# First edge stage of a graph network on one core: products of four tiles per bank up to four banks ahead, target scores one chunk ahead, rows returned by quarters, loops written out

## The diff under test

- The programs of all five engines for this stage are written out batch by batch, without loops.
- TensorE forms the products of four tiles (U = 4) in one bank of `psA` and signals once; it may be four banks ahead of the additions. VectorE adds four tiles per step, in eight steps of a chunk instead of portions of two or three tiles; the one-hots stand ahead of the first step.
- TensorE turns the target scores of batch n + 1 (`turned`) within chunk n, ScalarE builds the one-hots for them earlier, and fetches their input on its own queue.
- A quarter of the rows goes back to GpSimd as soon as its products are formed; index lists are loaded two batches ahead into a ring of six.
- The four clears of `sums1`, which the second layer uses, stand after batches 7, 15, 23 and 31 in SyncE's program instead of at its end.

```diff
-index = sb("index0", [P, R, B0], I32)
+RI = 6
+J = B0 // U
+index = sb("index0", [P, RI, B0], I32)
...
-        def load(n, g, r):
-            sp.wait_ge(s_batch, n + 1)
...
+        def indices(n):
+            if n >= RI:
+                sp.wait_ge(s_rows[n % R], 16 * B0 * ((n - RI) // R + 1))
+            sp.dma_start(index[:, n % RI, :], a["src_batches"][n:n + 1, :, :].rearrange("b p t -> (b p) t")).then_inc(s_index[n % RI], 16)
+        def limbs(n):
+            r = n % R
+            if n >= R:
+                sp.wait_ge(s_turned, pieces * (n - R + 1))
+            for k in range(B0):
+                if k % U == 0:
+                    firsts = windows(sp, n * B0 + k)
+                sp.dma_start(er[:, r, k, :], limbs0[bass.ds(firsts[k % U], P), :]).then_inc(s_erw[r], 16)
+        def flags(n):
+            r = n % R
+            if n >= R:
+                sp.wait_ge(s_msg, 4 * (n - R + 1))
+                sp.dma_start(marks[h * B0:(h + 1) * B0, r, :], edge_marks[n * B0:(n + 1) * B0, :]).then_inc(s_marks[r], 16)
+            sp.dma_start(rowm[:, r, :], tile_marks[n:n + 1, :]).then_inc(s_rowm[r], 16)
...
-        with sp.Fori(1, BATCHES // R) as g:
-            for r in range(R):
-                load(R * g + r, g, r)
-        for k in range(COPIES):
-            sp.dma_start(sums1[k].rearrange("(t p) c -> p t c", p=P), K[:, CZ:CEND].unsqueeze(1).to_broadcast([P, NPAD // P, W1])).then_inc(s_clear, 16)
+        for n in range(2):
+            indices(n)
+        for n in range(BATCHES):
+            if n + 2 < BATCHES:
+                indices(n + 2)
+            limbs(n)
+            flags(n)
+            if n % 8 == 7 and n // 8 < COPIES:
+                sp.dma_start(sums1[n // 8].rearrange("(t p) c -> p t c", p=P), K[:, CZ:CEND].unsqueeze(1).to_broadcast([P, NPAD // P, W1])).then_inc(s_clear, 16)
...
+        for n in range(BATCHES):
+            r = n % R
+            pool.wait_ge(s_index[n % RI], 16 * (n // RI) + 16)
+            for k in range(tail_tiles if n == last else B0):
+                if k % PIECE == 0:
+                    if n >= R:
+                        pool.wait_ge(s_sum, (n - R) * J + (k + PIECE) // U)
+                    pool.nop(nofuse=True)
                 nc.gpsimd.indirect_dma_start(
                     out=rows[:, r, k, :], out_offset=None, in_=table0[:, :],
-                    in_offset=bass.IndirectOffsetOnAxis(ap=index[:, r, k:k + 1], axis=0)).then_inc(s_rows[r], 16)
+                    in_offset=bass.IndirectOffsetOnAxis(ap=index[:, n % RI, k:k + 1], axis=0)).then_inc(s_rows[r], 16)
...
+        def fetch(n, q):
+            act.dma_start(relB[q], rel_f[n * B0 + q * PIECE:n * B0 + (q + 1) * PIECE, :].rearrange("t e -> (t e)").unsqueeze(0).to_broadcast([P, PIECE * P])).then_inc(s_rel[q], 16)
+        def one_hotsT(n, q):
+            act.wait_ge(s_rel[q], 16 * n + 16)
+            if n * pieces + q > 1:
+                act.wait_ge(s_turned, n * pieces + (q - 1))
+            nc.scalar.activation(relB[q], relB[q], ACT.Abs, bias=K[:, CN:CN + 1]).then_inc(s_abs, 1)
+            act.wait_ge(s_abs, n * pieces + (q + 1))
+            nc.scalar.activation(hotT[:, q % 2, :, :].rearrange("p t e -> p (t e)"), relB[q], ACT.Relu, bias=K[:, C1:C1 + 1], scale=-1.0).then_inc(s_hotT, 1)
...
+        def two(n, first):
+            if n < BATCHES:
+                for q in (first, first + 1):
+                    one_hotsT(n, q)
+                if n + 1 < BATCHES:
+                    act.wait_ge(s_hotT, n * pieces + (first + 2))
+                    for q in (first, first + 1):
+                        fetch(n + 1, q)
...
+        for q in range(pieces):
+            fetch(0, q)
+        two(0, 0)
+        two(0, 2)
+        two(1, 0)
...
+            two(n + 1, 2)
+            two(n + 2, 0)
...
-                between(2 * q, 2 * q + 2)
+            between(0)
 
...
-            between(8, 10)
...
+            between(1)
...
             nc.vector.tensor_tensor(weight[:, :], weight[:, :], whole[:, :], ALU.mult).then_inc(s_alpha, 1)
-            between(22, 25)
+            between(7)
...
                 nc.vector.tensor_tensor(own, own, alpha.unsqueeze(3).to_broadcast([P, part, H, F]), ALU.mult).then_inc(s_msg, 1)
-                between(25 + 2 * q, min(27 + 2 * q, B0))
...
+        def add(n, j):
+            if n < 0 or (n == last and j * U >= tail_tiles):
+                return
+            firsts = windows(dve, n * B0 + j * U)
+            if j == 0:
+                node = ACC[:, 0, bass.ds(firsts[0], 1)]
+                link(nc.vector.tensor_scalar(node, node, fadeC[:, n % 2:n % 2 + 1], None, ALU.mult))
+            dve.wait_ge(s_sum, n * J + (j + 1))
+            for u in range(U):
+                own = ACC[:, 0, bass.ds(firsts[u], P)]
+                nc.vector.tensor_tensor(own, own, psA[:, j % 4, u * P:(u + 1) * P], ALU.add).then_inc(s_free, 1)
+                dve.wait_ge(s_free, n * B0 + (j * U + u + 1))
+        for n in range(BATCHES):
+            chunk(n, lambda j: add(n - 1, j))
+        for j in range(J):
+            add(last, j)
...
+        def turned(n, q):
+            if n >= BATCHES:
+                return
+            r = n % R
+            if q == 0:
+                pe.wait_ge(s_erw[r], 16 * B0 * (n // R) + 16 * B0)
+            pe.wait_ge(s_hotT, n * pieces + (q + 1))
+            for k in range(q * PIECE, (q + 1) * PIECE):
+                done = nc.tensor.matmul(psE[:, k * 3 * H:(k + 1) * 3 * H], hotT[:, q % 2, k % PIECE, :], er[:, r, k, :], start=True, stop=True)
+            done.then_inc(s_turned, 1)
...
+        def sums(n, j):
+            if n < 0 or (n == last and j * U >= tail_tiles):
+                return
+            if j % 2 == 0:
+                pe.wait_ge(s_msg, 4 * n + (j // 2 + 1))
+            at = n * J + j
+            if at >= 4:
+                pe.wait_ge(s_free, U * (at - 3))
+            for u in range(U):
+                k = j * U + u
+                done = nc.tensor.matmul(psA[:, j % 4, u * P:(u + 1) * P], rows[:, n % R, k, 0:C], hots[n % 2][:, k, :], start=True, stop=True)
+            done.then_inc(s_sum, 1)
+        def chunk(n):
             pe.wait_ge(s_score, n + 1)
             pe.nop(nofuse=True)
             nc.tensor.transpose(psS[:, 0:P], score[:, :, :].rearrange("p h t -> p (h t)"), ident).then_inc(s_scoreR, 1)
-            between(8, 10)
+            sums(n - 1, 4)
...
             nc.tensor.transpose(psB[0:1, 0:R0], low[:, P - 1:P], ident)
             nc.tensor.transpose(psB[0:1, R0:2 * R0], whole[:, 0:1], ident).then_inc(s_tailS, 1)
-            between(17, 19)
+            sums(n - 1, 7)
+            turned(n + 1, 0)
             pe.wait_ge(s_share, n + 1)
...
-            between(19, 22)
+            turned(n + 1, 1)
...
             pe.nop(nofuse=True)
             nc.tensor.transpose(psP[:, 0:R0], weight[:, :], ident).then_inc(s_alphaT, 1)
-            between(22, B0)
...
+            for j in range(4):
+                sums(n, j)
+            turned(n + 1, 2)
+            turned(n + 1, 3)
+        for q in range(pieces):
+            turned(0, q)
+        for n in range(BATCHES):
+            chunk(n)
```

More of the change, by code:

```diff
@@ L615, in build @@
             (s_ready, s_hot, s_abs, s_hotT, s_turned, s_score, s_scoreR, s_low, s_tail, s_carry, s_carryC, s_peak, s_decay,
-             s_shift, s_exp, s_lowS, s_tailS, s_share, s_cols, s_alpha, s_alphaT, s_msg, s_sum, s_free, s_batch, s_chain) = (sem(n + "_e0") for n in (
+             s_shift, s_exp, s_lowS, s_tailS, s_share, s_cols, s_alpha, s_alphaT, s_msg, s_sum, s_free, s_chain) = (sem(n + "_e0") for n in (
                  "s_ready", "s_hot", "s_abs", "s_hotT", "s_turned", "s_score", "s_scoreR", "s_low", "s_tail", "s_carry",
                  "s_carryC", "s_peak", "s_decay", "s_shift", "s_exp", "s_lowS", "s_tailS", "s_share", "s_cols", "s_alpha",
-                 "s_alphaT", "s_msg", "s_sum", "s_free", "s_batch", "s_chain"))
+                 "s_alphaT", "s_msg", "s_sum", "s_free", "s_chain"))
             s_rows = gathered0
-            s_index, s_erw, s_marks, s_rowm = (sem(n, R) for n in ("s_index_e0", "s_erw_e0", "s_marks_e0", "s_rowm_e0"))
+            s_index = sem("s_index_e0", RI)
+            s_erw, s_marks, s_rowm = (sem(n, R) for n in ("s_erw_e0", "s_marks_e0", "s_rowm_e0"))
             s_rel = sem("s_rel_e0", pieces)
@@ L630, in _ @@
                 def _(sp):
-                    def load(n, g, r):
-                        sp.wait_ge(s_batch, n + 1)
-                        sp.dma_start(index[:, r, :], a["src_batches"][bass.ds(n, 1), :, :].rearrange("b p t -> (b p) t")).then_inc(s_index[r], 16)
-                        for h in range(H):
[L635 to L644, removed]
@@ L646, in _ @@
-                    sp.wait_ge(s_marked, 64)
-                    load(0, 0, 0)
-                    load(1, 0, 1)
-                    load(2, 0, 2)
-                    with sp.Fori(1, BATCHES // R) as g:
-                        for r in range(R):
```

(75 more changed lines are left out.)

## What the kernel has to compute

```python
h = (x @ W).reshape(-1, H, F)
el = (h * attn_l).sum(-1)
er = (h * attn_r).sum(-1)
e = jax.nn.leaky_relu(el[src] + er[dst], 0.2)
emax = jax.ops.segment_max(e, dst, num_segments=N)
ee = jnp.exp(e - emax[dst])
denom = jax.ops.segment_sum(ee, dst, num_segments=N)
alpha = ee / denom[dst]
msg = h[src] * alpha[:, :, None]
rst = jax.ops.segment_sum(msg, dst, num_segments=N)
```

## Where the time went without the edit

| | before |
| --- | --- |
| time, median of 3 runs (lowest to highest) | 9997.12 us (9979.98 to 9999.37) |
| the profiled execution: time / span | 9974.83 us / 9973.0 us |
| VectorE (DVE) busy in the span | 6414.2 us (64%) |
| GpSimd (POOL) busy | 7243.2 us (73%) |
| TensorE (PE) busy | 5434.8 us (54%) |
| L669, gathers of this stage | x1612, 1649.7 us busy, 1023 ns each; idle before them 779.9 us, of it issue 485.6 us |
| L807, additions of this stage | x1612, 462.3 us busy, 287 ns each; idle before them 615.4 us, of it 484.8 us for psA of L875 |
| granted TensorE clock in the stage | 0.51 |

### Its profile

The page is one execution under the profiler, slowest core; times in us unless marked ns, Lnnn a source line. Parts: engine busy times, 40 slices in busy tenths (PEclk is TensorE's granted clock), DMA queues, the critical chain, the costliest instruction groups (busy, mean ns, idle before and its releaser), DMA issues. The chain is left out here.

```text
span 9973.0 us, 139161 instructions
## 1 busy us (share of the span) xinstructions
PE 5434.8 (54%) x29478; PEld 4689.1 (47%) x29478; DVE 6414.2 (64%) x17554; ACT 1725.5 (17%) x3125; POOL 7243.2 (73%) x6460
## 2 busy tenths in 40 slices
PE   1444444444555555555555478888888544444443
PEld 1333333333454444454555367777677533333333
DVE  3666666666577777666666578888888633333334
ACT  0222222221222222211111111111111200000001
POOL 1777777775388888888888567777777577777775
PEclk7555555555655555555555599999999755555555
DMA  3444444446576777777777622222222222222221
GB/s 94 114 105 114 110 107 112 105 113 127 104 111 108 113 110 108 113 109 109 112 109 108 123 57 57 57 57 56 56 56 56 55 53 53 53 53 53 53 53 52
DMA packets 1090627, 865.10 MB, mean 87 GB/s; under 512 B 408696, under 2 KB 925183, under 8 KB 1089702
## 3 DMA queue, kind: packets, MB, share of 16 engines
q0 software_dynamic: 386880, 430.42, 25.2%
q1 hardware_dynamic: 702220, 427.58, 17.1%
q10 hardware_dynamic: 1036, 1.96, 0.1%
HBM read 709.41 MB, written 149.81 MB: 86 GB/s over the span
## 5 line engine op out<-in xcount | busy, mean ns | idle before, releaser
L1280 POOL DMA_INDIRECT sums<-sumrows,index x1612 | 2518.3, 1562 | 696.4 <-issue 319.7
L669 POOL DMA_INDIRECT rows<-table,index x1612 | 1649.7, 1023 | 779.9 <-issue 485.6
L1617 POOL DMA_INDIRECT rows<-table,index x1612 | 1521.9, 944 | 570.0 <-issue 490.4
L1421 POOL DMA_INDIRECT rows<-table,index x1612 | 1541.7, 956 | 513.7 <-issue 392.8
L1675 PE MATMUL psS<-hot,rows 128*128 128x128 f32 x3224 | 824.8, 437 | 1207.8 <-issue 1145.2
L1248 PE MATMUL psX<-same,hotW 128*128 128x128 f32 x3224 | 811.4, 431 | 979.1 <-DVE hotW L1151 978.2
L1675 PEld LDWEIGHTS psS<-hot,rows 128*128 128x128 f32 x3224 | 718.0, 328 | 1314.7 <-issue 1269.9
L1650 DVE TENSOR_TENSOR ACC<-ACC,psS 128x128 f32 x1612 | 465.6, 289 | 1201.4 <-PE psS L1675 1087.5
L1248 PEld LDWEIGHTS psX<-same,hotW 128*128 128x128 f32 x3224 | 703.8, 321 | 1098.4 <-DVE hotW L1151 1097.6
L1257 PE MATMUL psV<-win,mix 128*128 128x129 f32 x3224 | 791.4, 421 | 346.9 <-ACT mix L1214 341.8
L1512 PEld LDWEIGHTS psS<-hot,mid 128*128 128x128 f32 x6448 | 863.6, 195 | 37.1 <-issue 4.7
(11 more groups left out here) (306 smaller groups left out, 9393.5 us busy)
## 6 DMA issues: line engine op xcount, KB each, us to landing
win<-table SPq DMA_DIRECT2D x1612, 64.5 KB
srow<-src_f SPq DMA_DIRECT2D x403, 256.0 KB, 3.6
rows<-table,index POOLq DMA_INDIRECT x4836, 2.5
HN<-rel_f SPq DMA_DIRECT2D x102, 512.0 KB, 4.9
relB<-rel_f SPq DMA_DIRECT2D x102, 512.0 KB, 6.6
er<-limbs SPq DMA_DIRECT2D x1632, 3.0 KB
sums<-sumrows,index POOLq DMA_INDIRECT x1612
ACC<-edge_marks SPq DMA_DIRECT2D x204, 96.0 KB
```

The lines of the kernel that those rows point to most:

```text
L669: nc.gpsimd.indirect_dma_start(out=rows[:, r, k, :], out_offset=None, in_=table0[:, :], in_offset=bass.IndirectOffsetOnAxis(ap=index[:, r, ...
L1280: nc.gpsimd.indirect_dma_start(out=sums1[u][:, :], in_=sums[:, s, u, :], in_offset=None, compute_op=ALU.add, out_offset=bass.IndirectOffse ...
L1421: nc.gpsimd.indirect_dma_start(out=rows[:, n % R, u, :], out_offset=None, in_=table2[:, :], in_offset=bass.IndirectOffsetOnAxis(ap=index[: ...
L1617: nc.gpsimd.indirect_dma_start(out=rows[:, n % R, u, :], out_offset=None, in_=table3[:, :], in_offset=bass.IndirectOffsetOnAxis(ap=index[: ...
```

## A guess before measuring

GpSimd was to replace VectorE as the stage's limit, at 42.4 us a batch. The stage would end 97 us sooner and the handover win another 10: 9997 - 107 = 9890 us, range 9850 to 9930 us.

## Timing with the edit

New time over old: 0.9845, so faster.

| | before | after |
| --- | --- | --- |
| time, median of 8 runs | 9986.02 us (9979.98 to 9999.37) | 9834.83 us (9818.63 to 9841.08) |
| ratio, 95% interval | | 0.9845 (0.9835 to 0.9856) |
| profiled execution: span | 9973.0 us | 9829.5 us |
| gathers of the stage: busy, mean | 1649.7 us, 1023 ns | 1607.9 us, 997 ns |
| gathers over 1.2 us, of 1612 | 149 | 82 |

(The last row is counted over all gathers of the trace.)

The account below looks back on a forecast made before the run.

Parts of the forecast that it names:

- The main cause: VectorE in this stage: 87.4 of 400 us lost waiting for TensorE, about 12 us a batch of round trips, would be freed.
- about 35 us a batch: VectorE's need after the change, with four products per bank, four banks ahead and target scores a chunk early.
- GpSimd as the new limit: GpSimd's gathers and issue would bound the stage at 42.4 us a batch; of VectorE's 9 us only 2 count.
- the term of the gathers: GpSimd's 1612 gathers in the stage would last 2138 us and end near 2348 us instead of 2430.
- the 107 forecast: Total saving: stage ending 97 us sooner, plus another 10 us at the handover to the next stage.
- strongest risk: Four back-to-back VectorE builds hold GpSimd 5 us a batch more: 250 us lost, 10140 us; slower by over 0.2%: chance 0.04.
- Loading the index lists ahead and returning rows by quarters: Lists two batches ahead and rows by quarters would take away GpSimd's index-list wait, 18.4 us in 400.
- The small terms: After the last gather, about 58 us where 73 were; clears moved inside the stage and next weights not waiting, 10 us.
- the base: Time of the kernel before from which the forecast subtracted its savings: 9997 us.

## Review

### Why the direction was right and the size too small

**The main cause was forecast.** VectorE, which set the pace at 44.3 us a batch, was freed of its wait for TensorE's products, and the limit of the stage went over to GpSimd. Shown: the wait for products fell from 87.4 us to nothing in 400 us, and with TensorE kept from forming a group's products before all earlier additions were done (stricter than before the change, where four tiles could be ahead), all else as changed, it is back at 126.9 us and the kernel takes 10247.9 us. The forecast that VectorE would need about 35 us a batch holds as well (35.6 us). A small part of what VectorE won is another wait, which the forecast did not name. In the kernel before, from 300 to 2400 us (us in total, times, longest):

```profile
DVE ACC L188 <- issue: 27.0, 7, 3.9
```

The seven waits stand 266 us apart, six batches, which is one pass of VectorE's loop; in the changed kernel, written out, the longest wait of this kind from 300 to 2300 us is 0.5 us. The written-out programs were not tried alone.

**GpSimd as the new limit was forecast**, with 1.023 us a gather and 0.30 us of issue behind it. Shown twice: in the changed kernel gathers and their issue fill 399.8 of 400 us, and when the gathers alone were made shorter, by letting VectorE read one operand of its one-hot builds from PSUM, the kernel fell by another 80 us to 9754.4 us.

**The step that failed is the term of the gathers, 1612 x 1.326 = 2138 us**, the time that they were to last with GpSimd as the limit. It carried the mean gather over from the kernel before. VectorE compares lane numbers with edge data to build the one-hots of a batch in four operations of 1.22 us (the builds, L188), and these hold gathers; the term took for granted that they would go on holding them as they did. They did not: the mean gather fell to 0.997 us and the gathers lasted 2099 us. The mean of 1.023 us was a median of 0.944 us plus gathers held by a build. Before, two additions stood between one build and the next, some 2.0 to 2.4 us from start to start, and 149 gathers took over 1.2 us and lost 119 us. In the changed kernel four builds stand in a row, and only 82 gathers take over 1.2 us and lose 74 us. With two additions put back behind each build and nothing else, the mean was 1.029 us and the kernel took 9879.2 us, 111 us below the kernel before as measured beside it, close to the 107 forecast; with the builds farther apart, two groups of additions from one to the next, it took 9846.5 us. The timeline of the kernel before shows the old pattern:

```profile
1215.89 1.23 DVE L188 TENSOR_TENSOR HN<-K,REL 128x1024 f32<-128x1024 f32 x1 [0.27 <-DVE ACC L807]
...
1218.33 1.23 DVE L188 TENSOR_TENSOR HN<-K,REL 128x1024 f32<-128x1024 f32 x1 [0.16 <-DVE ACC L807]
...
1220.43 1.23 DVE L188 TENSOR_TENSOR HN<-K,REL 128x1024 f32<-128x1024 f32 x1 [0.16 <-DVE ACC L807]
...
1222.43 1.23 DVE L188 TENSOR_TENSOR HN<-K,REL 128x1024 f32<-128x1024 f32 x1 [0.16 <-DVE ACC L807]
```

```profile
1216.07 1.87 POOL L669 DMA_INDIRECT rows<-table,index  x1 [0.30 <-issue]
...
1220.77 1.70 POOL L669 DMA_INDIRECT rows<-table,index  x1 [0.30 <-issue]
1222.77 1.70 POOL L669 DMA_INDIRECT rows<-table,index  x1 [0.30 <-issue]
```

Into three of the four builds a gather starts 0.2 to 0.3 us after the build does, and each of them loses 0.8 to 0.9 us. The changed kernel, builds in a row (4.62 us for four):

```profile
1233.28 4.62 DVE L188 TENSOR_TENSOR HN<-K,REL 128x1024 f32<-128x1024 f32 x4
...
1234.45 2.00 POOL L683 DMA_INDIRECT rows<-table,index  x1 [0.30 <-issue]
...
1236.76 1.98 POOL L683 DMA_INDIRECT rows<-table,index  x1 [0.30 <-PE psA L869]
...
1239.04 0.94 POOL L683 DMA_INDIRECT rows<-table,index  x1 [0.30 <-issue]
```

The four builds of a batch cost two gathers about 1.05 us each. The forecast named this row of builds as its strongest risk: it saw that a gather in such a row took 2.0 us and priced that as a loss. It read the cost of one held gather, where the number of held gathers falls.

**A term that the sum lacked: the start.** The first gather starts at 200.1 us, not 210.4. In the code before, the first index list waits for a count that VectorE raises only after its clearing of `ACC`; the changed SyncE loads it without that wait. In the profiled executions of the changed kernel and of the five variants of it that were run, the first gather starts at 200 to 206 us, so this is worth 4 to 10 us.

**Loading the index lists ahead and returning rows by quarters was named as what takes GpSimd's wait away, and is not.** With both put back as they were before the kernel takes 9833.1 us, and the wait for index lists is 4.0 us from 300 to 2300 us. With both in place and no product formed ahead, GpSimd waits for free rows instead, 181.0 us in the stage. The 84 us that GpSimd waited for index lists in the kernel before were VectorE's lateness seen from GpSimd. The forecast had the result of this step right for another reason than it gave.

**The small terms held.** The stage ends 57.3 us after the last gather (58 forecast). From the end of the stage to the first scatter of the second layer it is 121.2 us where it was 130.4, 9.2 us won (10 forecast) from clearing the sums earlier; this was read from the two traces and not tried alone.

**The miss added up.** The end of the stage came 146.9 us earlier where the forecast had 97, and the time is 55 us below the 9890 forecast: 39 us are the gathers, 10 the earlier start and 11 the base, 9997 us from three executions where eight gave 9986. Some 5 us go the other way: later layers lost time, and the terms are read from profiled executions while the time is a median.

**Left open.** In the profiled executions the stage and the handover win 156 us and the whole span 143.5; some 12 us go again in layers that the change does not touch, about half of it in the second layer's scatter (3016 us where it was 3009). Why is not shown. Nor was it separated what four tiles to a bank, more products ahead and target scores a chunk early each did to VectorE's wait; shown is that it comes back when no products are formed ahead.

### What to carry to other kernels

When a change makes another engine the limit, price that engine's work without the interference that the old schedule caused: start from the median of its instruction, and ask where the instructions that hold it will stand. A wait of an engine that runs second may be the shadow of the first: free the first, and it goes by itself. A product formed whole groups ahead frees the adder; with groups of four and none ahead the kernel was 2.5% slower than before the change.

### What the runs showed of the hardware

A VectorE operation of 1.22 us with both inputs in SBUF held the gathers that GpSimd issues: in the kernel before all 149 gathers over 1.2 us had started inside a build, and ended 0.81 to 0.95 us after its end, at worst 2.0 us after their own start. With the builds reading one input from PSUM, 182 gathers started inside a build, and not one of 1612 was over 1.081 us. The same traces hold a comparison: VectorE's scaling of the rows is as long (1.22 us) and has one input in PSUM (`psAlpha`); of the 183 gathers that started inside one before the change, and of the 184 after it, none took over 0.961 us. The Trainium skill, "SBUF — State Buffer", section "SBUF: two separate sides", says that VectorE and GpSimd share one pair of SBUF ports under an exclusive lock, which a VectorE operation with two SBUF inputs takes for its whole length against a GpSimd operation that reads SBUF. The traces agree: the builds held gathers with two inputs in SBUF, up to 2.0 us, and with one they did not, 1.081 us at most. That it is the gather's reading of its index list, which lies in SBUF, that the lock stops is an inference.

The last of the four layers, which the change does not touch, has its lane numbers in PSUM already (its builds read `psK`): in the kernel before 2 of its 1612 gathers were over 1.2 us, where the third layer, with both inputs of its builds in SBUF, had 30. Fewer gathers met a build there, so this alone would prove little.

Back-to-back builds did not shut a gather out for all of their 4.62 us: in the changed kernel one started at 1234.45 us, as the second build began (1234.42), and ended at 1236.45, before the row ended at 1237.90.

The mean granted TensorE clock from 1000 to 1400 us was 0.51 before, about the level of 1.2 GHz, and 0.58 in the changed kernel, a mean between this level and that of 2.4 GHz, where the products of 16 tiles come in one run of 32 matmuls (6.4 us) instead of a few at a time; with the products formed group by group it was 0.50. That the runs of matmuls raised it fits the three traces and is not shown by itself. In the changed kernel it did not decide the time, as GpSimd set the pace.
